# Attention scores on two 64-row tiles of TensorE, and projection pieces issued ahead of the scores

## The chip, the cores and the metric

The kernel runs on the 8 cores of one Trainium2 chip, one batch element of 2048 tokens on each core, with no exchange between the cores. The time is that of the slowest core, in microseconds (us) of the device. In every core TensorE (PE) multiplies matrices from SBUF into PSUM, VectorE (DVE) and ScalarE (ACT) work on SBUF and PSUM element by element, GpSimd (POOL) does the same on SBUF alone, and SyncE (SP) starts most DMA transfers.

## The reference

One transformer layer with attention and feed-forward in parallel, both on the same normalised input (`T, C, H, Dh, DF = 2048, 1024, 16, 64, 4096`):

```python
xn = _layernorm(x)
# attention
q = (xn @ wq_w.T + wq_b).reshape(B, T, H, Dh)      # k and v alike
scores = einsum('bthd,bshd->bhts', q, k) * Dh ** -0.5
scores = where(x[:, :, 0] != 0, scores, -inf)      # key mask
attn = softmax(scores, axis=-1)
out = einsum('bhts,bshd->bthd', attn, v).reshape(B, T, C) @ wo_w.T + wo_b
# feed-forward with fake-quantised activations and ternary weights
h = bit_linear(xn, w1)                             # act_quant, weight_quant
h = silu(depthwise_conv1d(h, conv_w, conv_b))      # 3 taps along the tokens
ffn = bit_linear(h, w2)
return x + out + ffn
```

The dimension over which a score is summed is 64 (one head), half of TensorE's 128 rows.

## The kernel before

There are three stretches. In the **head** (to about 75 us) the 16 token tiles of 128 rows are normalised, transposed and kept as `xnT`, and the first projections are made. In the **attention** (to about 608 us) there are 512 steps. Step `g = it * 16 + kc` belongs to a head pair `hp = it // 4`, a block of 512 queries `it % 4`, and a tile of 128 keys `kc`. The **rest** (to the end) is the output projection and the feed-forward; the change doesn't touch it.

What an attention step needs:

- *Scores* (`scores(g)`, L503, on TensorE): two matmuls of 512 columns, one for each head of the pair (`hh`). The stationary operand is the tile of keys `kTv`, 128 rows: the first head in rows 0 to 63, the second in rows 64 to 127. The moving operand is `qz`, the queries of the pair, twice: for `hh = 0` with zeros in rows 64 to 127, for `hh = 1` with zeros in rows 0 to 63. So each matmul goes over all 128 rows, and the zeros take the other head out. The two results go to two banks of `psS`. `psS` has two such pairs, so `scores(g)` waits until the exponential of step g - 2 has read its pair (`p_e`, L512).
- *Exponential* (`exps`, L418, on ScalarE): one activation of 128x1024 from `psS` to `probs` (5 buffers).
- *PV* (`pv(g)`, L525, on TensorE): eight matmuls of 65 columns, each with its own weights of 128x128 from `probs`, added up in `psV` over the 16 steps of a query block. After the last one VectorE normalises (`norm`, L644) into `cn`, and only then may the first PV of the next block start (`cn_w`, L533). For that reason the PVs of the first three steps of a block are issued late (`late`, L276).

Beside them TensorE makes the projections of the next head pairs, cut into *pieces*: a job `k` or `q` is 8 matmuls of 512 columns (L467, L476), a job `v` 8 of 256 columns (L483), `t` and `x` are 4 transposes each of 128 columns (L489, L495). The jobs share the two banks of `psQ`, and VectorE empties a bank after each job (`evac`, L598) before the next job in that bank may start (`pq_ev`, L459). For a `q` job VectorE writes both halves of `qz` in one instruction with a mask (L613).

`place_jobs` (L190) decides at which step each piece is issued, from due times, a capacity for each step (`cap_full`, `cap_less`), and the number of steps that a bank needs to be emptied (`evac_steps`). From the first placement and the assumed VectorE times (`evac_us`) a second table spreads VectorE's stream work (weight sums, activation quantisation, weight quantisation, `strm_task`) over the steps, and the jobs are then placed again.

On TensorE the order is written out by hand (L552 to L558): in step i first `scores(i + 1)`, then the pieces of step i, then the PVs that are due.

Of the kernel before, what the change touches and what calls it, by code (L numbers as in the profile page):

```python
# [9 lines left out]
F32 = mybir.dt.float32  # L10
# [26 lines left out]
def _build():  # L37
# [25 lines left out]
    def sem(name):  # L63
        if name not in semn:
            semn[name] = E(nc.semaphore(name))
            cnt[name] = 0
        return semn[name]
# [20 lines left out]
    nmr = E(nc.sbuf_tensor("nmr", [128, 16], F32))  # L88
    mvar = E(nc.sbuf_tensor("mvar", [128, 2 * 16], F32))
    mvv = mvar.ap().rearrange("p (t k) -> p t k", k=2)  # L90
    hmask = E(nc.sbuf_tensor("hmask", [128, 2], F32))
    ln_w = E(nc.sbuf_tensor("ln_w", [128, 4 * 4], F32))
    shc = E(nc.sbuf_tensor("shc", [128, 16], F32))
    bst = E(nc.sbuf_tensor("bst", [128, 2 * 12], F32))
# [23 lines left out]
    qbuf = A(nc.sbuf_tensor("qbuf", [128, 2 * 1024], BF16))  # L118
    kT = A(nc.sbuf_tensor("kroll", [128, 2 * 2048], BF16))
    kTv = kT.ap().rearrange("p (s t) -> p s t", s=2)  # L120
    qz = A(nc.sbuf_tensor("qz", [128, 4 * 1024], BF16))
    v_sb = A(nc.sbuf_tensor("v_sb", [128, NT * H * 65], BF16))
    v_v = v_sb.ap().rearrange("p (t h d) -> p t h d", t=NT, h=H)
    probs = A(nc.sbuf_tensor("probs", [128, NP * 1024], BF16))
# [36 lines left out]
    for n in range(NT):  # L161
# [2 lines left out]
    strm_items += [("gap", 0)] + [("z", ch) for ch in range(NW)]  # L164
    part_us = {"w": [1.2], "x": [0.9, 1.2, 0.5, 1.8], "m": [0.3], "gap": [14.0],
               "z": [0.8, 0.8, 0.9]}
    evac_us = {"k": 0.75, "q": 1.2, "v": 0.5, "t": 0.75, "x": 0.65, "m": 1.0}
    norm_us = 1.3

    n_pieces = {"k": 8, "q": 8, "v": 8, "t": 1, "x": 1, "m": 1}  # L170
    last_piece = {k: n - 1 for k, n in n_pieces.items()}
    piece_cost = {"k": 1.0, "q": 1.0, "v": 0.55, "t": 0.3, "x": 0.3, "m": 0.5}
    evac_steps = {"k": 2, "q": 3, "v": 2, "t": 2, "x": 2, "m": 2}
    cap_full = [1.2, 2.4, 2.4, 0.6, 0.6] + [1.8] * 11
    cap_less = [1.0, 2.0, 2.0, 0.4, 0.4] + [1.2] * 11
    due = {}
# [150 lines left out]
    WQST = 16 * (NW // 4)  # L327

    def a_gload(g):
        for h in range(2):  # L330
            for m in range(2):
                g.memset(hmask[64 * m:64 * m + 64, h:h + 1],
                         1.0 if h == m else 0.0).then_inc(sem("hmask"), 1)
        g.wait_ge(sem("hmask"), 4)
        g.wait_ge(sem("x_l1"), 16)
        g.dma_start(out=wv_sb[:, 0:2048], in_=wv_d[0]).then_inc(sem("wv_l0"), 16)
        gv = [0]

        def dep(instr):
            instr.then_inc(sem("gv"), 1)  # L340
            gv[0] += 1
            g.wait_ge(sem("gv"), gv[0])

        def rsqrt(p):
            i0, i1 = LNG[p]
            cols = slice(i0, i1)
            ve, y, a, b = (ln_w[:, 4 * k:4 * k + i1 - i0] for k in range(4))
            g.wait_ge(sem("ln_v"), i1)
            dep(g.tensor_scalar(ve, mvv[:, cols, 1], EPS, None, OP.add))
            dep(g.tensor_scalar(y.bitcast(I32), ve.bitcast(I32), -0.5, RSEED, OP.mult, OP.add))  # L350
            for r in range(3):
                dep(g.tensor_tensor(a, y, y, OP.mult))
                dep(g.tensor_tensor(b, a, ve, OP.mult))
                dep(g.tensor_scalar(a, b, -0.5, 1.5, OP.mult, OP.add))
                if r < 2:
                    dep(g.tensor_tensor(y, y, a, OP.mult))
            dep(g.tensor_tensor(rstd[:, cols], y, a, OP.mult))
            dep(g.tensor_scalar(negm[:, cols], mvv[:, cols, 0], -1.0, None, OP.mult))
            g.tensor_tensor(nmr[:, cols], negm[:, cols], rstd[:, cols],
                            OP.mult).then_inc(sem("ln_s"), 1)  # L360

        for p in range(len(LNG)):
            rsqrt(p)
            if p == 1:
                g.dma_start(out=wqk[:, 1024:2048], in_=wk_d[0]).then_inc(sem("wk_l0"), 16)
                g.dma_start(out=wqk[:, 0:1024], in_=wq_d[0]).then_inc(sem("wq_l0"), 16)
            if p == 2:
                for dst, src in [(bvc[:], bv_d[:]), (cws[:], cw_d[:]), (cbc[:], cb_d[:]),
                                 (cwe[:], cwe_d[:]), (identf[:], idf_d[:]),
                                 (ones128[:], ones128_d[:])]:  # L370
                    g.dma_start(out=dst, in_=src).then_inc(sem("cst"), 16)
        g.wait_ge(sem("ln_x"), NT - 2)
        g.dma_start(out=wqk[:, 3072:4096], in_=wk_d[1]).then_inc(sem("wk_l1"), 16)
        g.dma_start(out=wqk[:, 2048:3072], in_=wq_d[1]).then_inc(sem("wq_l1"), 16)
        for n in range(1, 4):
            g.dma_start(out=wv_sb[:, n * 2048:(n + 1) * 2048], in_=wv_d[n]).then_inc(
                sem(f"wv_l{n}"), 16)
        for hp in range(2, NHP):
            o = (hp % 2) * 2048
            g.wait_ge(sem("pq_pe"), jidx[("k", hp - 2, 3)] + 1)  # L380
            g.wait_ge(sem("pq_pe"), jidx[("q", 4 * (hp - 2) + 3, 0)] + 1)
            g.dma_start(out=wqk[:, o + 1024:o + 2048], in_=wk_d[hp]).then_inc(  # L382
                sem(f"wk_l{hp % 2}"), 16)
            g.dma_start(out=wqk[:, o:o + 1024], in_=wq_d[hp]).then_inc(
                sem(f"wq_l{hp % 2}"), 16)
# [53 lines left out]
    def a_tensor(t):  # L439
# [63 lines left out]
        def scores(g):  # L503
            it, kc = divmod(g, NT)
            hp = it // NQB
            if 1 <= g < HS:
                t.wait_ge(sem("p_e"), g)
            elif g == HS:
                t.wait_ge(sem("ln_e"), 2 * NT)
                t.wait_ge(sem("p_e"), HS)  # L510
            elif g > HS:
                t.wait_ge(sem("p_e"), g - 1)  # L512
            b = 0 if g < HS else g % 2
            if kc == 0:
                t.wait_ge(sem("pq_ev"), jidx[("q", it, 0)] + 1)
            if it % NQB == 0 and kc % 4 == 0:
                t.wait_ge(sem("pq_ev"), jidx[("k", hp, kc // 4)] + 1)
            for hh in range(2):
                mm = t.matmul(psS[:, b * 1024 + hh * 512:b * 1024 + (hh + 1) * 512],  # L519
                              kTv[:, hp % 2, kc * 128:(kc + 1) * 128],  # L520
                              qz[:, (it % 4) * 1024 + hh * 512:(it % 4) * 1024 + (hh + 1) * 512],
                              start=True, stop=True)
            mm.then_inc(sem("p_s"), 1)

# [17 lines left out]
        for i in range(NT + 1):  # L542
# [7 lines left out]
            if i >= 6:  # L550
                scores(i - 6)
        for i in range(HS, NSTEP):  # L552
            if i + 1 < NSTEP:
                scores(i + 1)
            for job, p in step_pieces[i]:
                piece(job, p)
            for g in pv_at[i]:
                pv(g)  # L558
        for g in pv_at[NSTEP]:
# [4 lines left out]
    def a_vector(v):  # L564
# [33 lines left out]
        def evac(job):  # L598
# [6 lines left out]
                v.tensor_scalar(kTv[:, a % 2, b * 512:(b + 1) * 512], ps, bkc[:, a:a + 1], None,  # L605
                                OP.add).then_inc(sem("pq_ev"), 1)
            elif kind == "q":
                hp, o = a // NQB, (a % 4) * 1024
                if a >= 4:
                    v.wait_ge(sem("p_s"), NT * (a - 3))  # L610
                if a == 0:
                    v.wait_ge(sem("hmask"), 4)
                v.scalar_tensor_tensor(  # L613
                    qz[:, o:o + 1024].rearrange("p (h t) -> p h t", h=2),
                    ps.unsqueeze(1).to_broadcast([128, 2, 512]), bqc[:, hp:hp + 1],
                    hmask[:].unsqueeze(2).to_broadcast([128, 2, 512]),
                    OP.add, OP.mult).then_inc(sem("pq_ev"), 1)
            elif kind == "v":
                ev = v.tensor_scalar(v_v[:, a, 4 * b:4 * b + 4, 0:64],  # L619
                                ps[:, 0:256].rearrange("p (h d) -> p h d", h=4),  # L620
# [725 lines left out]
```

## Time and profile before

| | us |
|---|---|
| median of 3 runs | 1143.16 (1141.48 to 1145.53) |
| span of the profiled execution, slowest core | 1140.7 (the 8 cores: 1134.3 to 1140.7) |
| TensorE busy in it | 1065.1 (93%) |
| VectorE busy | 860.1 (75%) |
| ScalarE busy | 823.6 (72%) |
| GpSimd busy | 239.2 (21%) |

The span runs from the first to the last instruction of the slowest core; it is the profiled execution's own time as far as the page gives one, and the median of the runs is 2.5 us above it. The duration of a matmul in the rows is the time until its result is modelled to be written. Matmuls are pipelined, so what one costs in a dense row is the distance from its start to the next start, not its duration. Where two starts lie 0.22 us apart and each took 0.38 us, TensorE gives 0.22 us to each.

### The profile page before, as it was taken

The page shows a single profiled execution, that of the slowest core. Times are in us where ns is not written, and L with a number is a line of the kernel's source. Part 1 is how long each engine was busy: PE and PEld are TensorE (multiplying, and loading weights), DVE is VectorE, ACT ScalarE, POOL GpSimd, SP SyncE. Part 2 cuts the span into 40 slices and gives each one's busy share as a digit, 9 for nine tenths or more (in the row PEclk, how much of TensorE's full clock was granted, in tenths as well). Part 3 has the DMA queues.
Part 4 walks back from the last instruction along what each step waited for, and adds up shares of the span by engine and source line. Part 5 has one row for each costly group of instructions (what it writes and reads, how often), then busy time and mean ns, then how long its engine had stood idle before and what let it go on. Part 6 is the DMA issues. An engine that isn't in the chain of part 4 may idle for free.

```text
span 1140.7 us, 28133 instructions; the slowest of 8 cores (1134.3 to 1140.7 us)
## 1 busy us (share of the span) xinstructions
PE 1065.1 (93%) x8975; PEld 585.8 (51%) x9138; DVE 860.1 (75%) x1311; ACT 823.6 (72%) x1142; POOL 239.2 (21%) x266
## 2 busy tenths in 40 slices
PE   2789999999999999999889999999999999999998
PEld 1456565565666666565555444434444444444443
DVE  6648888988858888888814777867777777778866
ACT  3789888888999999999996655566666666566200
POOL 3300000000000000000030223233333333332684
PEclk9899999999999999999999999999999999999999
DMA  8666557565626757756480544573444444443352
GB/s 223 196 129 175 180 177 198 184 185 185 187 52 173 204 161 179 206 173 192 146 190 31 168 153 158 164 252 112 148 148 148 149 148 148 149 148 112 111 185 93
DMA packets 84059, 183.05 MB, mean 160 GB/s; under 512 B 24816, under 2 KB 28944, under 8 KB 83920
## 3 DMA queue, kind: packets, MB, share of 16 engines
q1 hardware_dynamic: 79248, 172.52, 49.0%
q0 software_dynamic: 4240, 8.69, 5.1%
q8 instruction: 80, 1.31, 0.5%
q14 instruction: 59, 0.48, 0.2%
q10 hardware_dynamic: 432, 0.04, 0.0%
HBM read 164.44 MB, written 25.17 MB: 166 GB/s over the span
## 4 chain that ended last, share of the span: by engine, by line
PE 72%; ACT 11%; issue 6%; DVE 6%; DMA 3%; POOL 1%; SPq 0%; ACTq 0%; DVEq 0%; another core or an unknown queue 0%; POOLq 0%
PE psC L940 17%; PE psA L958 16%; PE psS L519 12%; ACT probs L423 10%; PE psV L536 7%; PE psA L926 5%; PE psQ L467 4%; PE psQ L483 4%; PE psQ L476 3%; PE psC L958 2%; DMA xhead<-x 1%; DVE wsum L665 1%; DVE amw L1105 1%; PE psS L451 1%; PE psQ L495 1%
## 5 line engine op out<-in xcount | busy, mean ns | idle before, releaser
L423 ACT ACTIVATE probs<-psS 128x1024 bf16<-128x1024 f32 x512 | 506.3, 1023 | 42.4 <-PE psS L519 27.0
L519 PE MATMUL psS<-qz,kroll 128*128 128x512 bf16 x919 | 281.6, 378 | 17.2 <-ACT probs L423 7.0
L940 PE MATMUL psC<-xqT,w1q_sb 128*128 128x512 bf16 x986 | 237.4, 379 | 2.0
L536 PEld LDWEIGHTS psV<-v_sb,probs 128*128 128x128 bf16 x4096 | 185.0, 97 | 80.3 <-issue 4.1
L958 PE MATMUL psA<-w2q_sb,hq 128*128 128x512 fp8e4 x896 | 214.0, 381 | 8.8 <-DVE hq L1131 6.3
L844 POOL TENSOR_TENSOR h_act<-h_act,shb_sb 128x512 f32<-128x512 f32 x128 | 165.5, 1298 | 226.2 <-DVE hq L1131 199.8
L536 PE MATMUL psV<-v_sb,probs 128*128 128x65 bf16 x4096 | 199.5, 193 | 3.0 <-DVE cn L654 1.9
L940 PEld LDWEIGHTS psC<-xqT,w1q_sb 128*128 128x128 fp8e4 x1024 | 98.7, 98 | 115.4 <-issue 1.0
L1089 DVE SCALAR_TENSOR_TENSOR u_sb<-psC,cws,u_sb 128x511 f32<-128x511 f32 x128 | 95.8, 749 | 79.3 <-ACT u_sb L869 58.0
L958 PEld LDWEIGHTS psA<-w2q_sb,hq 128*128 128x128 bf16 x896 | 87.2, 98 | 117.3 <-issue 15.4
L863 ACT ACTIVATE u_sb<-psC,edge,cws 128x1 f32<-128x1 f32 x96 | 33.8, 352 | 125.8 <-PE psC L940 125.8
L869 ACT ACTIVATE u_sb<-psC,cws 128x511 f32<-128x511 f32 (+1 forms) x128 | 87.3, 682 | 28.1 <-PE psX L950 28.1
L1092 DVE SCALAR_TENSOR_TENSOR u_sb<-psC,cws,u_sb 128x511 f32<-128x511 f32 x128 | 96.0, 750 | 13.3
L1131 DVE TENSOR_SCALAR hq<-h_act,meff,meffneg 128x512 bf16<-128x512 f32 x128 | 87.6, 691 | 21.0 <-POOL h_act L844 13.4
L886 ACT ACTIVATE h_act<-u_sb,cbc 128x512 f32<-128x512 f32 x128 | 92.2, 720 | 0.0
L519 PEld LDWEIGHTS psS<-qz,kroll 128*128 128x128 bf16 x1024 | 67.9, 98 | 36.5 <-issue 31.5
L483 PE MATMUL psQ<-wv_sb,xnT 128*128 128x256 bf16 x512 | 81.9, 275 | 1.6 <-ACT xnT L413 0.7
L382 POOL DMA_DIRECT2D wqk<-wk_t x6 | 3.2, 531 | 379.7 <-PE psQ L476 379.7
L467 PE MATMUL psQ<-xnT,wqk 128*128 128x512 bf16 x251 | 78.6, 385 | 3.1 <-DVE v_sb L619 2.5
L895 ACT ACTIVATE ab<-h_act 128x512 f32<-128x512 f32 x128 | 80.0, 626 | 0.1
L476 PE MATMUL psQ<-xnT,wqk 128*128 128x512 bf16 x247 | 78.2, 378 | 0.8 <-DVE xqT L633 0.4
L665 DVE TENSOR_REDUCE wsum<-strm 128x1 f32<-128x1024 f32 x64 | 76.2, 1210 | 1.6 <-DMA strm<-w_t 1.6
(106 smaller groups left out, 1026.6 us busy)
## 6 DMA issues: line engine op xcount, KB each, us to landing
strm<-w_t SPq DMA_DIRECT2D x128, 512.0 KB, 4.6
w2q_sb<-w2q_stage SPq DMA_DIRECT2D x112, 256.0 KB, 2.7
w1q_sb<-w1q_stage SPq DMA_DIRECT2D x64, 256.0 KB, 3.0
xhead<-x SPq DMA_DIRECT2D x16, 512.0 KB, 6.8
strm<-x SPq DMA_DIRECT2D x16, 512.0 KB, 5.1
xarea<-x SPq DMA_DIRECT2D x16, 512.0 KB, 6.2
res_stage<-xarea SPq DMA_DIRECT2D x16, 512.0 KB, 3.2
xarea<-res_stage SPq DMA_DIRECT2D x16, 512.0 KB, 5.7
```

The lines of the kernel that those rows point to most:

```text
L423: s.activation(out=probs[:, (i % NP) * 1024:(i % NP + 1) * 1024], in_=psS[:, b * 1024:(b + 1) * 1024], func=AF.Exp, scale=0.125, bias=-B0) ...
L467: mm = t.matmul(ps, wqk[:, o:o + 128], xnTv[:, p, b * 512:(b + 1) * 512], start=(p == 0), stop=(p == 7))
L476: mm = t.matmul(ps, wqk[:, o:o + 128], xnTv[:, p, qb * 512:(qb + 1) * 512], start=(p == 0), stop=(p == 7))
L483: mm = t.matmul(ps[:, 0:256], xnTv[:, p, a * 128:(a + 1) * 128], wv_sb[:, b * 2048 + p * 256:b * 2048 + (p + 1) * 256], start=(p == 0), st ...
L519: mm = t.matmul(psS[:, b * 1024 + hh * 512:b * 1024 + (hh + 1) * 512], kTv[:, hp % 2, kc * 128:(kc + 1) * 128], qz[:, (it % 4) * 1024 + hh ...
L536: mm = t.matmul(psV[:, hh * 512 + qt * 65:hh * 512 + (qt + 1) * 65], probs[:, o:o + 128], v_v[:, kc, 2 * hp + hh, :], start=(kc == 0 and q ...
L844: g.tensor_tensor(h_unit(r), h_unit(r), shb_unit(r), OP.mult).then_inc(sem("f_qa"), 1)
L886: s.activation(out=h_act[:, o:o + 512], in_=u_sb[:, (g % 3) * 512:(g % 3 + 1) * 512], func=AF.Silu, bias=cbc[:, jc:jc + 1]).then_inc(sem(" ...
L940: mm = t.matmul(mbank(g), w1q_sb[:, o + cc * 256:o + cc * 256 + 128], xqTv[:, cc, tb * 512:tb * 512 + 512], start=(cc == 0), stop=(cc == N ...
L958: return t.matmul(gbank(k, j), hq[:, o:o + 128], w2q_sb[:, w:w + 512], start=(jc == 0), stop=(jc == NJC - 1))
L1089: v.scalar_tensor_tensor(ua[:, 1:512], ps[:, 0:511], cws[:, jc * 3:jc * 3 + 1], ua[:, 1:512], OP.mult, OP.add).then_inc(sem("f_o2"), 1)
L1092: v.scalar_tensor_tensor(ua[:, 0:511], ps[:, 1:512], cws[:, jc * 3 + 2:jc * 3 + 3], ua[:, 0:511], OP.mult, OP.add).then_inc(sem("f_cv"), 1)
```

## The change

Four things change:

1. `qz` (4 x 1024 columns, with zeros) becomes `qT` (4 x 512 columns, without). The two matmuls of a step's scores take 64 rows each: rows 0 to 63 for the first head, rows 64 to 127 for the second, of keys and of queries.
2. VectorE empties a `q` job with a plain `tensor_scalar` of 512 columns in place of the masked 1024 columns; `hmask` and its memsets on GpSimd go.
3. The planner's numbers for a `q` job are 0.75 in place of 1.2 (VectorE's time) and 2 in place of 3 steps until its bank is free. Of the 502 steps from the tenth on, 181 get other pieces and 97 other stream work.
4. In TensorE's loop the pieces of step i are issued before `scores(i + 1)`, not after.

```diff
-    evac_us = {"k": 0.75, "q": 1.2, "v": 0.5, "t": 0.75, "x": 0.65, "m": 1.0}
+    evac_us = {"k": 0.75, "q": 0.75, "v": 0.5, "t": 0.75, "x": 0.65, "m": 1.0}
...
-    evac_steps = {"k": 2, "q": 3, "v": 2, "t": 2, "x": 2, "m": 2}
+    evac_steps = {"k": 2, "q": 2, "v": 2, "t": 2, "x": 2, "m": 2}
...
             for hh in range(2):
+                rows = slice(hh * 64, (hh + 1) * 64)
                 mm = t.matmul(psS[:, b * 1024 + hh * 512:b * 1024 + (hh + 1) * 512],
-                              kTv[:, hp % 2, kc * 128:(kc + 1) * 128],
-                              qz[:, (it % 4) * 1024 + hh * 512:(it % 4) * 1024 + (hh + 1) * 512],
+                              kTv[rows, hp % 2, kc * 128:(kc + 1) * 128],
+                              qT[rows, (it % 4) * 512:(it % 4 + 1) * 512],
                               start=True, stop=True)
...
         for i in range(HS, NSTEP):
+            for job, p in step_pieces[i]:
+                piece(job, p)
             if i + 1 < NSTEP:
                 scores(i + 1)
-            for job, p in step_pieces[i]:
-                piece(job, p)
             for g in pv_at[i]:
                 pv(g)
...
-                v.scalar_tensor_tensor(
-                    qz[:, o:o + 1024].rearrange("p (h t) -> p h t", h=2),
-                    ps.unsqueeze(1).to_broadcast([128, 2, 512]), bqc[:, hp:hp + 1],
-                    hmask[:].unsqueeze(2).to_broadcast([128, 2, 512]),
-                    OP.add, OP.mult).then_inc(sem("pq_ev"), 1)
+                v.tensor_scalar(qT[:, o:o + 512], ps, bqc[:, hp:hp + 1], None,
+                                OP.add).then_inc(sem("pq_ev"), 1)
```

TensorE's order at the start of the second query block, steps 16 to 21, before. `psS` rows are scores, `psQ` rows pieces of the job for the keys of the next head pair, `psV` rows PVs.

```order
76 L519 MATMUL psS<-qz,kroll 128x512 x2
77 L467 MATMUL psQ<-xnT,wqk 128x512 x2
78 L519 MATMUL psS<-qz,kroll 128x512 x2
79 L467 MATMUL psQ<-xnT,wqk 128x512 x2
80 L519 MATMUL psS<-qz,kroll 128x512 x2
81 L467 MATMUL psQ<-xnT,wqk 128x512
82 L536 MATMUL psV<-v_sb,probs 128x65 x16
83 L519 MATMUL psS<-qz,kroll 128x512 x2
84 L467 MATMUL psQ<-xnT,wqk 128x512
85 L536 MATMUL psV<-v_sb,probs 128x65 x16
```

The same place after the change:

```order
76 L461 MATMUL psQ<-xnT,wqk 128x512 x2
77 L514 MATMUL psS<-qT,kroll 128x512 x2
78 L461 MATMUL psQ<-xnT,wqk 128x512 x2
79 L514 MATMUL psS<-qT,kroll 128x512 x2
80 L461 MATMUL psQ<-xnT,wqk 128x512
81 L514 MATMUL psS<-qT,kroll 128x512 x2
82 L531 MATMUL psV<-v_sb,probs 128x65 x16
83 L461 MATMUL psQ<-xnT,wqk 128x512
84 L514 MATMUL psS<-qT,kroll 128x512 x2
85 L531 MATMUL psV<-v_sb,probs 128x65 x16
```

Each piece has moved ahead of one pair of score matmuls. Between two pairs there stand the same instructions, PVs and then pieces in place of pieces and then PVs; after the first two PVs of a block (row 82) a piece now stands between them and the next scores.

On VectorE, the place of the sixth `q` job, before (L613) and after (L606):

```order
126 L665 TENSOR_REDUCE wsum<-strm 128x1 x2
127 L633 CAST xqT<-psQ 128x4x128
128 L613 SCALAR_TENSOR_TENSOR qz<-psQ,bqc,hmask 128x1024
129 L671 TENSOR_SCALAR strm<-strm,negm,rstd 128x1024
130 L649 RECIPROCAL rden<-psV 128x8
131 L654 TENSOR_TENSOR cn<-psV,rden 128x4x64 x2
132 L675 TENSOR_REDUCE tiny<-strm 128x1
```

```order
126 L655 TENSOR_REDUCE wsum<-strm 128x1 x2
127 L623 CAST xqT<-psQ 128x4x128
128 L661 TENSOR_SCALAR strm<-strm,negm,rstd 128x1024
129 L606 TENSOR_SCALAR qT<-psQ,bqc 128x512
130 L665 TENSOR_REDUCE tiny<-strm 128x1
131 L639 RECIPROCAL rden<-psV 128x8
132 L644 TENSOR_TENSOR cn<-psV,rden 128x4x64 x2
```

The emptying of the `q` job is half as wide, and the stream work around it has moved by one instruction: a reduction now stands ahead of the normalisation in this block.

## Rows read from the trace of the kernel before

**Rows 1.** The page, part 1: busy time, share of the span, instructions.

```profile
PE 1065.1 (93%) x8975; PEld 585.8 (51%) x9138; DVE 860.1 (75%) x1311; ACT 823.6 (72%) x1142; POOL 239.2 (21%) x266
```

**Rows 2.** The page, part 4: the chain that ended last, by engine, by line.

```profile
PE 72%; ACT 11%; issue 6%; DVE 6%; DMA 3%; POOL 1%; SPq 0%; ACTq 0%; DVEq 0%; another core or an unknown queue 0%; POOLq 0%
PE psC L940 17%; PE psA L958 16%; PE psS L519 12%; ACT probs L423 10%; PE psV L536 7%; PE psA L926 5%; PE psQ L467 4%; PE psQ L483 4%; PE psQ L476 3%; PE psC L958 2%; DMA xhead<-x 1%; DVE wsum L665 1%; DVE amw L1105 1%; PE psS L451 1%; PE psQ L495 1%
```

**Rows 3.** Busy time by stretch: PE, PEld, DVE, ACT, POOL, clock, DMA, GB/s.

```profile
76.40:490.20 413.80, 400.27 (x4735) 253.43 (x4823) 344.97 (x513) 380.83 (x383) 6.35 (x12) 1.00 0.63 176
490.20:608.00 117.80, 106.47 (x1278) 64.66 (x1297) 72.38 (x110) 115.15 (x119) 11.52 (x11) 1.00 0.60 162
76.40:320.00 243.60, 233.16 (x2762) 147.22 (x2813) 211.34 (x307) 219.21 (x221) 3.18 (x6) 1.00 0.62 183
320.00:490.20 170.20, 167.11 (x1976) 106.22 (x2012) 133.63 (x206) 161.62 (x162) 3.17 (x6) 1.00 0.64 166
```

**Rows 4.** Weight loads by line, 76.4 to 608.4 us: one for each matmul.

```profile
L536 PEld LDWEIGHTS psV<-v_sb,probs 128*128 128x128 bf16 x4024 | 182.1, 97 | 80.0 <-issue 4.1
L519 PEld LDWEIGHTS psS<-qz,kroll 128*128 128x128 bf16 x1000 | 65.6, 98 | 35.8 <-issue 31.3
L483 PEld LDWEIGHTS psQ<-wv_sb,xnT 128*128 128x128 bf16 x384 | 36.2, 97 | 26.0 <-issue 0.7
L476 PEld LDWEIGHTS psQ<-xnT,wqk 128*128 128x128 bf16 x240 | 22.6, 97 | 25.5 <-issue 1.6
L467 PEld LDWEIGHTS psQ<-xnT,wqk 128*128 128x128 bf16 x224 | 20.9, 97 | 27.8 <-issue 7.4
L489 PEld LDWEIGHTS psQ<-identb_s,cn 128*128 128x128 bf16 x124 | 9.2, 97 | 7.9 <-issue 1.6
L495 PEld LDWEIGHTS psQ<-identb_s,qbuf 128*128 128x128 bf16 x128 | 9.0, 97 | 10.5 <-issue 5.8
```

**Rows 5.** Timeline of TensorE, one dense step: start, us, what.

```profile
250.73 0.38 PE L519 MATMUL psS<-qz,kroll 128*128 128x512 bf16 x1
250.95 0.49 PE L483 MATMUL psQ<-wv_sb,xnT 128*128 128x256 bf16 x3
251.27 0.41 PE L536 MATMUL psV<-v_sb,probs 128*128 128x65 bf16 x8
251.51 0.60 PE L519 MATMUL psS<-qz,kroll 128*128 128x512 bf16 x2
251.95 0.60 PE L483 MATMUL psQ<-wv_sb,xnT 128*128 128x256 bf16 x4
```

**Rows 6.** Timeline of ScalarE, the last two rows of exponentials.

```profile
561.39 30.89 ACT L423 ACTIVATE probs<-psS 128x1024 bf16<-128x1024 f32 x32 [0.16 <-PE psS L519]
592.62 15.33 ACT L423 ACTIVATE probs<-psS 128x1024 bf16<-128x1024 f32 x16 [0.34 <-PE psV L536]
```

**Rows 7.** Timeline at the start of a query block: DVE, PE, ACT.

```profile
121.18 0.20 DVE L649 RECIPROCAL rden<-psV 128x8 f32<-128x8 f32 x1
122.06 0.86 PE L536 MATMUL psV<-v_sb,probs 128*128 128x65 bf16 x16 [0.78 <-DVE cn L654]
123.51 3.08 ACT L423 ACTIVATE probs<-psS 128x1024 bf16<-128x1024 f32 x3 [1.27 <-PE psS L519]
```

**Rows 8.** Groups of instructions by line: count, busy us, mean ns, idle before.

```profile
L519 PE MATMUL psS<-qz,kroll 128*128 128x512 bf16 x919 | 281.6, 378 | 17.2 <-ACT probs L423 7.0 <-issue 2.7
L536 PE MATMUL psV<-v_sb,probs 128*128 128x65 bf16 x4096 | 199.5, 193 | 3.0 <-DVE cn L654 1.9 <-ACT probs L423 0.5
L613 DVE SCALAR_TENSOR_TENSOR qz<-psQ,bqc,hmask 128x1024 bf16<-128x1024 f32 x32 | 41.0, 1282 | 22.7 <-PE psQ L476 21.9 <-remote 0.7
L605 DVE TENSOR_SCALAR kroll<-psQ,bkc 128x512 bf16<-128x512 f32 x32 | 24.0, 749 | 20.0 <-PE psQ L467 19.3 <-remote 0.6
```

**Rows 9.** Timeline, a first weight load after a pause and its matmul.

```profile
585.73 0.13 PEld L519 LDWEIGHTS psS<-qz,kroll 128*128 128x128 bf16 x2 [0.24 <-issue]
585.76 0.59 PE L519 MATMUL psS<-qz,kroll 128*128 128x512 bf16 x2
```

More of the change, by code:

```diff
@@ L90, in _build @@
     mvv = mvar.ap().rearrange("p (t k) -> p t k", k=2)
-    hmask = E(nc.sbuf_tensor("hmask", [128, 2], F32))
     ln_w = E(nc.sbuf_tensor("ln_w", [128, 4 * 4], F32))
@@ L120, in _build @@
     kTv = kT.ap().rearrange("p (s t) -> p s t", s=2)
-    qz = A(nc.sbuf_tensor("qz", [128, 4 * 1024], BF16))
+    qT = A(nc.sbuf_tensor("qT", [128, 4 * 512], BF16))
     v_sb = A(nc.sbuf_tensor("v_sb", [128, NT * H * 65], BF16))
@@ L329, in a_gload @@
     def a_gload(g):
[L330 to L334, printed above, removed]
         g.wait_ge(sem("x_l1"), 16)
@@ L607, in evac @@
             elif kind == "q":
-                hp, o = a // NQB, (a % 4) * 1024
+                hp, o = a // NQB, (a % 4) * 512
                 if a >= 4:
                     v.wait_ge(sem("p_s"), NT * (a - 3))
-                if a == 0:
-                    v.wait_ge(sem("hmask"), 4)
-                v.scalar_tensor_tensor(
-                    qz[:, o:o + 1024].rearrange("p (h t) -> p h t", h=2),
-                    ps.unsqueeze(1).to_broadcast([128, 2, 512]), bqc[:, hp:hp + 1],
-                    hmask[:].unsqueeze(2).to_broadcast([128, 2, 512]),
-                    OP.add, OP.mult).then_inc(sem("pq_ev"), 1)
+                v.tensor_scalar(qT[:, o:o + 512], ps, bqc[:, hp:hp + 1], None,
+                                OP.add).then_inc(sem("pq_ev"), 1)
             elif kind == "v":
```

## The prediction, made before the changed kernel was run

> **What bounds the kernel now.** I read the shares of the page first, then its chain, then the attention in stretches, and last the dense timelines. TensorE is busy 93% of the span [rows 1] and makes up 72% of the chain, with scores at 12%, the exponential at 10% and PV at 7% [rows 2]. The output projection and the feed-forward behind 608 us are not touched, so only the attention counts, and there the bound changes on the way.
>
> The attention ran its last 502 steps from 76.4 to 608 us. Up to 490.2 us there are 383 exponentials in 413.8 us, 1.080 us a step; behind that 119 in 117.8 us, 0.990 a step [rows 3]. ScalarE alone could go faster: 32 exponentials in 30.89 us, the last lasting 1.02, are (30.89 - 1.02) / 31 = 0.9635 us a step, and the last 16 give 0.954 [rows 6]. So ScalarE bounds the last stretch, nearly, and not the first.
>
> TensorE's step, from starts: the scores take 251.95 - 251.51 = 0.44 us, one matmul of 512 columns 0.22, one of 256 columns 0.107 (0.32 for three), the eight of PV 251.51 - 251.27 = 0.24, or 0.03 each [rows 5]. Scores and PV make 0.68. The pieces are 464 of 512 columns, 384 of 256 and 252 of 128 (I take a quarter of 0.22, 0.055) [rows 4]: 102 + 41 + 14 = 157 us. With 502 x 0.68 = 341 that is 498 of the 531.6 us. The planner puts 78 of the wide pieces and 28 of the 128-column transposes into the 119 last steps. So a step of the first 383 has 85 + 41 + 12 = 138 us / 383 = 0.36 of pieces, 1.04 in all against 1.080 measured: TensorE is the bound there, with 0.04 a step lost. The last 119 need 0.84. What is lost is mostly VectorE's doing: at the start of a block PV waited 0.78 us for `cn`, because the normalisation began only at 121.18, and the exponential then starved for 1.27 us [rows 7]. VectorE is busy 211.3 of 243.6 us up to 320 us and 133.6 of 170.2 behind it [rows 3].
>
> **The change part by part.**
>
> *Two tiles.* 1004 score matmuls in this stretch keep 512 columns and lose half of their rows. The trace has no matmul on fewer than 128 rows, so both what two tiles give and what changing the tile shape costs must be bounded. What they can give: if both run side by side, the scores take 0.22 in place of 0.44, 0.22 less a step; if in turn, nothing. What the change of shape costs: every step now goes from 128 rows to 64 and back, twice a step whatever the order of pieces. Below, it costs nothing. Above, the first matmul of a shape waits until the last of the other has left the array: a 512-column matmul is in flight 378 ns and gives way after 220, a 65-column one 193 and 30 [rows 5, 8], so 0.16 us behind each, and then its weight load is not hidden either, 0.03 from load to matmul after a pause [rows 9]. That is 2 x (0.16 + 0.03) = 0.38 us a step.
>
> I take tiles side by side, and the upper cost: matmuls of one shape overlap because each new one follows through the same rows, and what the rows show of "in flight" is the only measured size for a stop between shapes. Scores then take 0.22 + 0.38 = 0.60, against 0.44: 0.16 more a step.
>
> The Trainium skill ("TensorEngine Tiling (Array Packing)", Key Properties) says that changing the tiling mode, not just the tile, drains TensorE. It gives no time; the trace has no such switch, so no row bears it out. It speaks against this change. By it alone any sum between the two bounds would do.
>
> The sum for the first 383 steps: 1.04 + 0.16 = 1.20 us. VectorE needs 344.97 / 383 = 0.90 a step and ScalarE 0.96, both well below, so I let the lost 0.04 go: VectorE catches up under the longer step. 383 x 1.20 = 460 us against 413.8: +46. For the rest, the planner's pieces come to 0.29 us a step in steps 394 to 425 and 0.21 in 426 to 457 (its pieces times the prices above), then little: 32 x (0.84 + 0.29) + 32 x (0.84 + 0.21) + 55 x 0.9635 = 36 + 34 + 53 = 123 against 117.8: +5. In the last 55 steps TensorE needs 0.84 + 0.07 at most, under ScalarE's 0.96, and the first stop of a step falls into TensorE's wait. Ten steps of the head add at most 10 x 0.16 = 2, and TensorE has pauses there; I take 0.
>
> *Emptying `q`.* 32 instructions go from 1282 ns to the 749 of the same shape of `k` [rows 8]: 17 us off VectorE, 30 of the 32 in the attention. Under a step of 1.20 it hides behind TensorE entirely, 0. If VectorE sets the pace it is worth up to its 0.53 x 30 = 16 us; that end belongs to the second case below. `hmask` and its four small memsets at the start are off every path, 0.
>
> *Planner and order.* The same pieces, moved by steps; the asserts keep the due times. Each piece stands one pair of scores earlier, so it may meet a bank that VectorE has not emptied, and then the scores queue behind it. And where PV waits late for `cn` [rows 7], a piece of up to 0.22 us now stands between that PV and the scores on which ScalarE starves. 31 block starts x 0.22 = 7 us is the upper end. Moving pieces ahead of a score that would wait anyway gains, where TensorE is early, up to the same size. With TensorE as the bound neither counts: 0, with -7 and +7 kept for the range. No DMA is added or moved past a wait; the weight loads on GpSimd's queue wait for jobs as before.
>
> Sum: 1140.7 + 46 + 5 = 1192 of span; the runs stand 2.5 above: 1194. If the second tile's load isn't hidden by the first tile's matmul, that is 0.03 x 447 = 13 more, 1207. I take 1196.
>
> **The rivals.**
>
> *The stop is cheap (faster).* With the lower bound the scores take 0.22 and a step of TensorE 0.82, and ScalarE and VectorE set the pace. ScalarE's floor is 502 x 0.9635 = 484 us, 48 below now. It won't be reached: VectorE's 211.3 us up to 320 us are 0.96 a step, less 7 of shorter `q`, 0.92 against 0.9635, in order and with waits, so starved block starts stay. I take 1.03, 0.98 and 0.97 a step for the three stretches: 228 + 159 + 115 = 502, 30 less: 1114. If the stop costs only half, 0.19 in all, scores take 0.41 and the step loses 0.03 of 1.08: 383 x 0.03 = 12 less, 1131. For it: TensorE is the bound, and ScalarE and VectorE leave it 0.12. Against it: everything hangs on a stop below 0.22 a step; from there on the sign turns.
>
> The Trainium skill ("TensorE: Matmul & The Clock Gate", Part 3) says that matmuls on different row groups run concurrently, starting about 4 ns apart, and that a weight load for another row group is pulled ahead. That is the gain of this rival; the page prices bursts on one tile shape. No row here shows either.
>
> *The tiles run in turn.* With stops: scores 0.44 + 0.38, a step 1.42, 383 x 1.42 = 544, +130, and about +25 behind it: 1298. Without stops: no change in TensorE's sum, VectorE's 16 us hidden mostly: 1141. Against both: the two go to different rows and different banks.
>
> *Only the order costs.* If tiles and stops cancel, the piece behind a late PV decides: +7, 1150, from 0.02 us a step on.
>
> **How the numbers follow.** Full stops at both switches, tiles side by side: 0.50, at 1180 to 1212. Tiles in turn with stops 0.04. Order alone 0.02. Cheap or half stops 0.35, at 1110 to 1138. Cancelling, or in turn without stops, 0.09. A measurement here tells about 0.3%, 3.4 us, from no change. Slower 0.56, same 0.09, faster 0.35. Most likely 1196, with 1180 to 1212 as that case's own range; for 8 in 10 the range must take in the faster case: 1112 to 1215. It leaves out 0.04 above for tiles in turn, and a little at each end.
>
> **What would show it.** In the new profile the score pair should start together, not 0.22 apart (side by side), the first PV or piece should start some 0.4 us behind them and not 0.22 (the stop), and the first score matmul about 0.2 behind the last PV or piece where ScalarE isn't waited for. There should be about 18 fewer exponentials in each 200 us (167 against 185) before step 394, with ScalarE idle for scores at almost every step and VectorE waiting for jobs. The prediction is wrong if score pairs stand within 0.3 us of what follows: then ScalarE's rows run on at 0.96 and the attention ends before 590 us. If they stand 0.22 apart as now, the tiles run in turn.

## The result, and the profile after

| | before | after |
|---|---|---|
| median of the runs (18 each, side by side) | 1142.69 us | 1136.1 us |
| ratio of the times | | 0.9942, 95% interval 0.9928 to 0.9956 |
| span of the profiled execution, slowest core | 1140.7 us | 1131.9 us |

The change makes the kernel faster, by 0.58% or 6.6 us. The forecast was 1196 us, 53 slower than before; its range (1112 to 1215) held the time. Now and then an execution on the 8 cores is some per cent longer, with a lower granted clock on the cores of one die; such ones are in the medians and left out of all ratios.

The page after, parts 1, 4 and 5, where they answer to [rows 1, 2, 8]:

```profile
PE 1052.6 (93%) x9014; PEld 517.4 (46%) x9138; DVE 845.4 (75%) x1311; ACT 816.6 (72%) x1142; POOL 239.1 (21%) x262
...
PE 65%; ACT 19%; issue 7%; DVE 6%; DMA 1%; POOL 1%; ACTq 0%; SPq 0%; DVEq 0%; another core or an unknown queue 0%; POOLq 0%
...
L514 PE MATMUL psS<-qT,kroll 64*128 64x512 bf16 x1024 | 200.0, 386 | 22.4 <-ACT probs L417 14.7
L531 PE MATMUL psV<-v_sb,probs 128*128 128x65 bf16 x4096 | 205.5, 195 | 0.9 <-ACT probs L417 0.7
```

The scores keep TensorE busy 200 us and not 282, yet its whole busy time falls by 12.5 us only. A busy row counts a matmul until its end is modelled, overlaps and all, so neither number says what the scores cost. The chain has moved to ScalarE (11% before, 19% now, 17% at the exponential). So one has to look at starts. The timeline of TensorE after (core 0: start, us, what, and in brackets the idle time before), two dense steps:

```profile
251.97 0.39 PE L514 MATMUL psS<-qT,kroll 64*128 64x512 bf16 x2
...
252.28 0.30 PEld L531 LDWEIGHTS psV<-v_sb,probs 128*128 128x128 bf16 x8 [0.23 <-issue]
252.29 0.42 PE L531 MATMUL psV<-v_sb,probs 128*128 128x65 bf16 x8
...
252.54 0.59 PE L461 MATMUL psQ<-xnT,wqk 128*128 128x512 bf16 x2
...
253.07 0.39 PE L514 MATMUL psS<-qT,kroll 64*128 64x512 bf16 x2
```

Four things are to be seen, against [rows 5]:

- *The tiles run side by side.* Two matmuls of 386 ns together last 0.39 us. The record starts of the two lie 3 ns apart at the median (505 pairs between 76 and 600 us of core 3), where the padded pairs lay 215 ns apart.
- *Leaving the tiles costs 0.10 us.* From the pair (251.97) to the first PV (252.29) are 0.32 us; a 512-column matmul in one shape gives way after 0.22. Over core 3 the median is 318 ns against 215 (here and below of distances between starts, 76 to 600 us).
- *The weight load stops too.* The first PV's weights are loaded at 252.28, not at the start of the pair; PEld idles 0.23 us. Before, the load of a next matmul ran under the one in front of it.
- *Entering them costs 0.10 us too.* Two pieces of 512 columns from 252.54 give 0.53 us to the next pair, 253.07, where 0.44 would do. Over core 3, medians: 311 ns from a last wide piece (215 before), 127 ns from a last PV in the kernels with the old order (30 before).

So a pair costs TensorE 0.097 + 0.003 + 0.318 = 0.42 us. By the same medians the padded pair cost 0.215 + 0.215 = 0.43 (0.44 in [rows 5]), so 0.012 us is gained. The pair is ready 0.21 us earlier once it has started, which matters where ScalarE waits for it.

Cores differ by a few us in the head, so I compare one core (3) over the same exponentials: from the 11th (the 76 us of the prediction) to the 233rd, to the 395th, to the last. Stretches of before, and then of after: length, PE, PEld, DVE, ACT, POOL, clock, DMA, GB/s.

```profile
76.10:319.80 243.70, 237.05 (x2826) 147.88 (x2825) 212.00 (x308) 220.02 (x223) 3.52 (x7) 1.00 0.62 183
319.80:490.00 170.20, 170.04 (x2010) 105.94 (x2008) 133.72 (x208) 161.49 (x164) 2.82 (x6) 1.00 0.62 166
490.00:605.70 115.70, 108.15 (x1285) 63.88 (x1281) 71.52 (x108) 113.13 (x119) 11.52 (x11) 1.00 0.61 165
```

```profile
75.10:315.00 239.90, 234.06 (x2837) 116.95 (x2836) 206.10 (x309) 218.54 (x222) 4.23 (x8) 1.00 0.64 185
315.00:484.40 169.40, 166.71 (x2006) 81.50 (x2003) 128.39 (x207) 158.82 (x163) 2.11 (x4) 1.00 0.67 166
484.40:598.00 113.60, 101.97 (x1280) 52.01 (x1277) 68.41 (x108) 110.53 (x118) 11.67 (x11) 0.98 0.63 168
```

3.8 us come in the first stretch, 0.8 in the second, 2.1 in the last: 6.7 in all, the 6.6 of the medians. VectorE is 6 us shorter in the first. That sum hides larger terms of both signs, as the experiments show.

### The profile page after: what moved, and what is told of

It reads as the page before. It is cut to its first block, busy times and chain, and to the rows that moved or that the text cites. A ratio compares the mean times of both kernels' runs of the same rounds, so it can differ in the third digit from the quotient of the medians.

```text
span 1131.9 us, 28166 instructions; the slowest of 8 cores (1128.2 to 1131.9 us)
## 1 busy us (share of the span) xinstructions
PE 1052.6 (93%) x9014; PEld 517.4 (46%) x9138; DVE 845.4 (75%) x1311; ACT 816.6 (72%) x1142; POOL 239.1 (21%) x262
## 4 chain that ended last, share of the span: by engine, by line
PE 65%; ACT 19%; issue 7%; DVE 6%; DMA 1%; POOL 1%; ACTq 0%; SPq 0%; DVEq 0%; another core or an unknown queue 0%; POOLq 0%
ACT probs L417 17%; PE psC L930 17%; PE psA L948 16%; PE psV L531 8%; PE psS L514 7%; PE psA L916 5%; PE psQ L477 4%; PE psQ L461 2%; PE psC L948 2%; DMA xhead<-x 1%; PE psQ L470 1%; DVE wsum L655 1%; DVE amw L1095 1%; PE psS L445 1%; DVE xarea L1138 1%
## 5 line engine op out<-in xcount | busy, mean ns | idle before, releaser
L417 ACT ACTIVATE probs<-psS 128x1024 bf16<-128x1024 f32 x512 | 499.5, 1027 | 40.6 <-PE psS L514 26.0
L514 PE MATMUL psS<-qT,kroll 64*128 64x512 bf16 x1024 | 200.0, 386 | 22.4 <-ACT probs L417 14.7
L531 PE MATMUL psV<-v_sb,probs 128*128 128x65 bf16 x4096 | 205.5, 195 | 0.9 <-ACT probs L417 0.7
L531 PEld LDWEIGHTS psV<-v_sb,probs 128*128 128x128 bf16 x4096 | 151.1, 98 | 101.9 <-issue 101.3
L514 PEld LDWEIGHTS psS<-qT,kroll 64*128 64x128 bf16 x1024 | 51.3, 92 | 155.8 <-issue 151.5
L655 DVE TENSOR_REDUCE wsum<-strm 128x1 f32<-128x1024 f32 x64 | 76.4, 1209 | 0.0
L1095 DVE TENSOR_TENSOR amw<-amw,ab 128x1024 f32<-128x1024 f32 x60 | 74.3, 1238 | 0.0
L461 PE MATMUL psQ<-xnT,wqk 128*128 128x512 bf16 x218 | 68.3, 386 | 2.4 <-ACT probs L417 0.6
```

The costliest lines, as they stand in the source:

```text
L417: s.activation(out=probs[:, (i % NP) * 1024:(i % NP + 1) * 1024], in_=psS[:, b * 1024:(b + 1) * 1024], func=AF.Exp, scale=0.125, bias=-B0) ...
L461: mm = t.matmul(ps, wqk[:, o:o + 128], xnTv[:, p, b * 512:(b + 1) * 512], start=(p == 0), stop=(p == 7))
L531: mm = t.matmul(psV[:, hh * 512 + qt * 65:hh * 512 + (qt + 1) * 65], probs[:, o:o + 128], v_v[:, kc, 2 * hp + hh, :], start=(kc == 0 and q ...
L655: v.reduce_sum(wsum[:, n:n + 1], strm_slot((kind, n)), axis=AX, apply_absolute_value=True).then_inc(sem("sm_done"), 1)
```

## The experiments

All ratios are to the kernel before, measured beside each run, with 95% intervals. Stretches are those of core 3 where no core is named; in the first one the cores of a kernel differ by up to 2.4 us, in the last kernel below by 5.6.

**The order alone.** Padded scores, old planner numbers:

```diff
         for i in range(HS, NSTEP):
+            for job, p in step_pieces[i]:
+                piece(job, p)
             if i + 1 < NSTEP:
                 scores(i + 1)
-            for job, p in step_pieces[i]:
-                piece(job, p)
             for g in pv_at[i]:
                 pv(g)
```

> The kernel before with only the order changed: pieces ahead of the scores, padded queries, full 128-row scores, old planner numbers. Theory T (the tiles give the gain: a pair of scores costs 0.22 and two stops of 0.10 = 0.42 instead of 0.44, and is ready earlier): order is worth nothing, ratio to before 0.998 to 1.002. Rival O (the order gives the gain, because a piece fills TensorE's wait for the exponential): ratio 0.994 or lower. Rival P (a piece behind a late PV holds up the scores): 31 block starts x up to 0.22 us, ratio 1.003 to 1.006.

Measured: 1150.2 us, 1.0055 (1.0035 to 1.0074). The order loses 6 us. All three stretches are longer: 245.2, 172.8, 117.7 us. Theory T (order worth nothing) and rival O (order gives the gain) both fall; the size is that of rival P, which says nothing yet on its mechanism. The middle stretch shows one. There TensorE never waited over 0.15 us for the exponential before, and with the new order it waits 3.3 us in ten waits, once in each block of queries, always in front of the scores of the block's fifth step (kc = 4). The changed kernel has the same ten waits, 2.7 us on each of its 8 cores. One of them on core 3:

```profile
325.94 0.39 PE L514 MATMUL psS<-qT,kroll 64*128 64x512 bf16 x2
...
326.26 0.39 PE L470 MATMUL psQ<-xnT,wqk 128*128 128x512 bf16 x1
...
326.86 0.39 PE L514 MATMUL psS<-qT,kroll 64*128 64x512 bf16 x2 [0.20 <-ACT probs L417]
```

A single piece stands between two pairs of scores, in rows 79 to 81 of the order after the change. So it isn't the case, as the remark under those rows has it, that the same instructions stand between two pairs: in front of kc = 4 the new order has the few pieces of step 3 behind the PVs of step 2, of which there are none.

**The tiles alone.** The masked emptying stays; each matmul takes its 64 rows of the padded queries:

```diff
-                              kTv[:, hp % 2, kc * 128:(kc + 1) * 128],
-                              qz[:, (it % 4) * 1024 + hh * 512:(it % 4) * 1024 + (hh + 1) * 512],
+                              kTv[rows, hp % 2, kc * 128:(kc + 1) * 128],
+                              qz[rows, (it % 4) * 1024 + hh * 512:(it % 4) * 1024 + (hh + 1) * 512],
```

> The kernel before with only the two 64-row tiles: the queries are still written twice with zeros by the masked 1282 ns instruction, but each score matmul takes 64 rows of keys and queries. Old order, old planner. Theory T: ratio 0.994 to 0.997; pairs start together, PV or piece 0.32 us behind. Rival O (order) or rival V (VectorE's shorter emptying of the query job gives it): ratio 0.999 to 1.002.

Measured: 1136.17 us, 0.9933 (0.9907 to 0.996). The tiles give 7.6 us by themselves. Its stretches:

```profile
77.10:320.10 243.00, 233.39 (x2825) 137.00 (x2824) 211.88 (x308) 218.74 (x223) 3.44 (x7) 1.00 0.62 184
320.10:486.50 166.40, 166.24 (x2009) 96.94 (x2007) 133.68 (x207) 158.99 (x164) 2.92 (x6) 1.00 0.69 169
486.50:598.30 111.80, 102.06 (x1284) 56.39 (x1283) 71.53 (x108) 109.60 (x118) 11.51 (x11) 0.98 0.66 171
```

Little is gained where VectorE is busy 212 of 243 us (0.7 us on core 3, 1.7 by the medians of the 8 cores), and 3.8 and 3.9 us behind it. In the middle stretch TensorE's busy time fills it as before (166.24 of 166.4).

**Tiles, plain emptying, new planner, old order.** The changed kernel with its loop turned back.

> The changed kernel with the old order (scores first, then pieces), so tiles, plain emptying and new planner numbers. Theory T: as the changed kernel, ratio to before 0.993 to 0.996. Rival O: 0.999 to 1.001. If order helps only where the pair is short, this is slower than the changed kernel by 2 to 4 us.

Measured: 1127.49 us, 0.9865 (0.9845 to 0.9884), clear of the changed kernel's 0.9928 to 0.9956. This version beats both. Its stretches:

```profile
76.20:313.50 237.30, 232.36 (x2829) 136.75 (x2828) 205.33 (x308) 217.89 (x223) 4.21 (x8) 1.00 0.68 188
313.50:479.90 166.40, 166.24 (x2004) 96.78 (x2002) 128.20 (x206) 158.81 (x163) 2.56 (x4) 1.00 0.65 169
479.90:592.00 112.10, 102.18 (x1285) 56.35 (x1283) 68.89 (x108) 109.78 (x119) 11.68 (x11) 0.98 0.65 170
```

Against the tiles alone it is 5.7 us shorter in the first stretch, where VectorE has 6.6 us less to do, and the same behind it.

**One tile.** The changed kernel with both score matmuls on rows 0 to 63; the second head's scores are the first head's.

```diff
-                rows = slice(hh * 64, (hh + 1) * 64)
+                rows = slice(0, 64)
```

> The changed kernel with both score matmuls of a pair on rows 0 to 63 (so the second head's scores are computed from the first head's rows): the stops between shapes stay, what is taken away is only that the two run side by side. If side by side is worth 0.22 us and a stop 0.10 us each, a pair costs 0.64 us, TensorE's step in the first 383 goes from about 1.03 to 1.25, and the time rises by 383 x 0.19 + 5 to 15 us for the rest = 75 to 90 us, ratio 1.065 to 1.08. If the stop is really part of the pair's start (the second tile's load) and not of the change of shape, the rise is smaller, 40 to 60 us.

Measured: 1248.27 us, 1.0821 (1.079 to 1.0852). By the ratios that is 100 us over the changed kernel; I expected 75 to 90. Its timeline (core 3):

```profile
250.41 0.60 PE L514 MATMUL psS<-qT,kroll 64*128 64x512 bf16 x2
...
250.94 0.54 PEld L531 LDWEIGHTS psV<-v_sb,probs 128*128 128x128 bf16 x16 [0.42 <-issue]
250.94 0.66 PE L531 MATMUL psV<-v_sb,probs 128*128 128x65 bf16 x16
```

The pair lasts 0.60 and gives way after 0.53 us, 0.21 more than on two tiles. Side by side is what pays for the stops. The three stretches of core 3 are 279.1, 200.7 and 135.0 us, so 39, 31 and 21 us longer than the changed kernel's. The first two, at full clock, come to 70.5 us, which the expected 383 x 0.19 = 73 nearly meets: the loss is 0.18 and 0.19 us a step. In the middle stretch that is the 0.21 less the waits for the exponential, which are gone. What I had too small is the rest, 5 to 15 us. There the granted clock was 0.93 on core 3: it fell to the lower level at 672 us, in the last blocks without pieces, and came back at 696.

**Four stops.** Tiles in the old order, with a matmul of 128 rows and one column between the two of a pair. Its column is written over by the second.

```diff
+                if hh == 1:
+                    t.matmul(psS[:, b * 1024 + 512:b * 1024 + 513],
+                             kTv[:, hp % 2, kc * 128:(kc + 1) * 128],
+                             qT[:, (it % 4) * 512:(it % 4) * 512 + 1],
+                             start=True, stop=True)
```

> Tiles in the old order, with one extra matmul of 128 rows and one column between the two score matmuls (its result is overwritten by the second). That makes four changes of shape a step in place of two, and the tiles run in turn. From the starts in the traces a change costs 0.10 us: a pair should take 0.10 + 0.22 + 0.10 + 0.03 + 0.10 + 0.22 + 0.10 = 0.87 against 0.42 us, start to start 0.32 from the first tile to the extra matmul and 0.13 from there to the second; with TensorE the bound nearly everywhere the time rises by 0.45 x 500 = 200 to 225 us over the tiles with the old order. If the stop belongs to the waits at the scores and not to the shape, the extra pair of changes is free and the rise is that of tiles in turn, 95 to 115 us.

Measured: 1795.84 us, beyond every expectation, and the cores say why:

```profile
core 1: 1337.4 us, clock 0.977
core 2: 1339.7 us, clock 0.975
core 3: 1792.0 us, clock 0.669
```

Cores 1, 2 and 4 took 1337 to 1340 us, the other five 1788 to 1792. On those the granted clock fell to 0.5, the lower of the two levels (1.2 GHz), at about 82 us and stayed there to the end of the attention. The other three test the price of a stop, as long as they kept the clock, and core 1 kept it up to 753 us. Timeline of core 1:

```profile
251.59 0.39 PE L519 MATMUL psS<-qT,kroll 64*128 64x512 bf16 x1
...
251.90 0.18 PE L515 MATMUL psS<-qT,kroll 128*128 128x1 bf16 x1
...
252.01 0.39 PE L519 MATMUL psS<-qT,kroll 64*128 64x512 bf16 x1
...
252.33 0.11 PEld L470 LDWEIGHTS psQ<-xnT,wqk 128*128 128x128 bf16 x2 [0.23 <-issue]
```

Tile to extra matmul 0.31, extra to tile 0.11, tile to piece 0.32: with 0.10 ahead of the first, 0.84 in place of 0.42. What comes of it, from the 233rd exponential of core 1 to the 395th and to the last:

```profile
402.40:636.60 234.20, 234.20 (x2166) 126.24 (x2164) 130.39 (x207) 166.06 (x163) 2.33 (x4) 1.00 0.48 120
636.60:803.00 166.40, 165.29 (x1399) 81.53 (x1398) 68.75 (x108) 119.81 (x117) 11.56 (x11) 0.85 0.42 115
```

The middle stretch is 234.2 us against 166.4 on core 3 with two stops, 0.42 us a step, just what the starts say (0.45 was expected). The spans of the three cores are 212 to 219 us above those of the same cores with two stops (1120 to 1126). That this lies inside the expected 200 to 225 is in part luck, for in the last stretch the clock was at 0.85: these cores too fell to the lower level, from 753 to 808 us. The rival (an extra pair of changes is free, 95 to 115 us) falls. The stop belongs to the change of shape, in both directions.

**Old planner numbers**, with tiles, plain emptying, old order: `evac_us` of q back to 1.2, `evac_steps` to 3.

> Tiles, plain emptying of the query job, old order, and the old planner numbers (1.2 us and 3 steps for a query job). If VectorE's 17 us are what the step from tiles alone (0.9933) to tiles with emptying and planner (0.9865) is made of: ratio 0.986 to 0.989. If the planner's numbers are: 0.992 to 0.995.

Measured: 1129.61 us, 0.9891 (0.9868 to 0.9915). The intervals of this and of the new numbers overlap. Its stretches on core 3 are 239.1, 166.4 and 110.4 us. So of the 5.7 us in the first 3.9 is the shorter emptying and 1.8 the planner; by the medians of the 8 cores (242.0, 239.3, 237.2) it is 2.7 and 2.1. Both expectations on the cause were half right.

**Capacity tables one step later**, in the changed kernel:

```diff
-    cap_full = [1.2, 2.4, 2.4, 0.6, 0.6] + [1.8] * 11
-    cap_less = [1.0, 2.0, 2.0, 0.4, 0.4] + [1.2] * 11
+    cap_full = [1.8, 1.2, 2.4, 2.4, 0.6, 0.6] + [1.8] * 10
+    cap_less = [1.2, 1.0, 2.0, 2.0, 0.4, 0.4] + [1.2] * 10
```

> The changed kernel, new order kept, with the planner's capacity tables moved one step later (1.8, 1.2, 2.4, 2.4, 0.6, 0.6, then 1.8; the same for the later table). Theory C (the order costs time because the table keeps pieces out of steps 3 and 4, and with pieces ahead of the scores it is the pieces of the next step, 5, that stand with step 4's sixteen PVs between two pairs of scores): the loss goes, ratio to before 0.986 to 0.989, as with the old order. Rival W (a piece that waits for its bank holds up the scores behind it, wherever it stands) or rival G (pieces ahead of scores lose in every step alike): ratio stays 0.992 to 0.996.

Measured: 1134.31 us, 0.9932 (0.9909 to 0.9955). Theory C, as put, falls: the loss doesn't go. The stretches of core 3 (239.1, 169.3, 111.3) are 3.2 us shorter than the changed kernel's, mostly in the last, where that core's clock now stayed at 1.00; by the medians of the cores that kept the clock (521.6 and 519.3 in all) it is 2.4 us. The middle stretch, 169.4 before the shift and 169.3 with it, doesn't move. Two things cancel there. The ten waits in front of kc = 4, 2.7 us, are all gone, so the theory was right on them. But the shifted tables also place 14 more pieces in this stretch, 10 of 512 columns and 4 of 128 (392 `psQ` matmuls on core 3, not 378), and 10 fewer in the last: 10 x 0.215 + 4 x 0.055 = 2.4 us of work moved into the stretch that TensorE bounds. So the shift is no clean test of the waits.

**The same with padded scores.**

> The kernel before with the new order (as the run with the order alone, 1.0055) and the planner's capacity tables moved one step later. With the tiles this removed most of TensorE's waits for the exponential in front of scores, and took 3 to 4 us off the attention of undisturbed cores, half of what the order costs there; the other half went with PV matmuls that start 30 ns and not 29 ns apart behind a pair on tiles, which padded scores do not show. Theory: with padded scores the whole loss is waits, so ratio 0.999 to 1.002. Rival: the order costs something else as well that the tables don't reach, ratio 1.003 to 1.0055.

Measured: 1145.72 us, 1.0018 (1.0002 to 1.0033), against 1.0055 with the order alone (1.0035 to 1.0074). Most of the loss is gone, not all of it, and the interval spans both expectations. Here too the ten waits of the middle stretch are gone, and here too ten more wide pieces stand in it. Who waited for whom, core 3, 75 to 605 us (us, times, longest us), in the kernel before, with the order alone, and with the tables shifted:

```profile
ACT probs L423 <- PE psS L519: 21.5, 50, 2.5
...
PE psS L519 <- ACT probs L423: 5.1, 16, 0.8
```

```profile
ACT probs L423 <- PE psS L519: 25.0, 69, 2.5
PE psS L519 <- ACT probs L423: 14.9, 52, 0.8
```

```profile
ACT probs L423 <- PE psS L519: 19.9, 54, 2.5
PE psS L519 <- ACT probs L423: 8.2, 32, 0.8
```

With the new order both engines wait for each other more: TensorE stands 9.8 us more in front of scores for the exponential. The tables were made for the old order. They leave little room (0.6) in steps 3 and 4, which have sixteen PVs each, while steps 1 and 2 have none. Between two score pairs the old order puts the pieces and PVs of one step, the new one the PVs of one step and the pieces of the next. That is why kc = 4 waits. The shift takes 6.7 of the 9.8 us away.

**Room for the normalisation**: `norm_us = 2.6` in place of 1.3, in the version with the old order.

> Tiles, plain emptying, new planner, old order, and norm_us 2.6 in place of 1.3, so that less stream work is placed at the step in which VectorE normalises a block. Theory N (in steps 16 to 240 the late normalisation costs 0.3 us a block, the exponential of step 5 comes 1.26 us after the one before and not 0.96): 3 to 4 us faster than with 1.3, ratio to before 0.982 to 0.985. Rival: VectorE's whole work is the limit there, and room at one step is taken from others: no change, 0.986 to 0.988.

Measured: 1135.68 us, 0.9943 (0.9922 to 0.9965). With 1.3 the ratio was 0.9865, so this is slower, not faster. The first stretch takes 241.8 us on core 0, and it takes 246.3 on core 3, one of three on which the clock also fell for a while (at 192 us, just after TensorE had waited 3.1 us for a bank of `psQ`):

```profile
77.00:323.30 246.30, 234.36 (x2829) 137.23 (x2828) 204.99 (x308) 217.97 (x222) 4.41 (x8) 0.99 0.60 180
```

VectorE's work is the same 205 us, and the other stretches don't change (166.3, 111.0). So it is where the stream work stands that costs, not how much of it there is, and the planner's sums don't see it. Theory N falls, the rival too, for it expected no change. The traces show what collides: in this stretch TensorE waits 5.4 to 9.9 us, depending on the core, for banks of `psQ` that VectorE has not emptied, against 3.0 to 3.2 with 1.3. The longest wait on core 3, those 3.1 us, was for a `k` job whose emptying came on VectorE behind stream work that was itself waiting for its DMA (2.2 and 1.0 us).

## Why the prediction was wrong

The terms on core 3, from the 11th to the last exponential, in the order in which the kernels add them. In the second, fourth and fifth row its last stretch stands at clock 0.98, which is worth about 1.3 us:

| | us | change |
|---|---|---|
| before | 529.6 | |
| tiles | 521.2 | -8.4 |
| plain emptying | 515.9 | -5.3 |
| new planner numbers | 515.8 | -0.1 (1.8 less in the first stretch, 1.7 more in the last, at clock 0.98) |
| new order (the changed kernel) | 522.9 | +7.1 |

*The step that failed is the size of the stop.* The prediction took the upper bound, "2 x (0.16 + 0.03) = 0.38 us a step", from the time a matmul is in flight. It measured 0.10 at each switch, 0.20 a step, weight load included. What a stop waits for is thus not the whole 378 - 215 = 163 ns for which the records show a matmul in flight behind its last column. Which part of the 0.10 us is the array running empty and which the load that can't be hidden stays open, for no run takes one away without the other. The sign hung on that number, and the prediction said so: it turned at 0.22 a step. Between two bounds with the turning point about in the middle, "the only measured size" was no reason to sit on one of them.

The Trainium skill ("TensorEngine Tiling (Array Packing)", Key Properties) says that a change of tiling mode drains TensorE. The traces agree, with 0.10 us at 2.4 GHz, which the page doesn't price. The Trainium skill ("TensorE: Matmul & The Clock Gate", Part 3) has matmuls on different row groups start about 4 ns apart; here they start 3 ns apart.

*Tiles side by side* was right. Scores then take 0.42 us, which is nearly the prediction's half-stop case (0.41). It put that at 1131 with a loss of 0.03 from each of the 383 steps. That 1136 came out close to it is luck, for it is the sum of terms of both signs that the case didn't have. The sum over the pair's own starts gives 0.012 x 383 = 5 us, and even that is taken back: with tiles the matmuls behind a pair follow each other more slowly. In the middle stretch of core 3, with the old order, wide pieces stand 222 ns apart in the mean and not 215, and those of 256 columns 113 and not 109; with transposes and PVs that is 2.0 us in sum. No run shows why. So of the 8.4 measured nearly nothing is throughput. A pair is complete 0.21 us sooner after it starts, and that is what pays: in front of scores the starts of the middle stretch stood 4.6 us in sum beyond their medians before, in many waits under 0.15 us, and 0.8 with the tiles. In the last stretch, which ScalarE bounds, the step falls from 0.99 to 0.95. I had left this latency out.

*Emptying `q`* was put at 0 with "up to 16 us" where VectorE sets the pace. It is worth 3.9 us in the first stretch on core 3 (2.7 by the medians of the cores) and nothing in the second; in the last, the clock accounts for most of the 1.4. So VectorE does set part of the pace up to 320 us, at 87% busy.

*The order* was put at 0 with -7 and +7. It is +7.1 with tiles and +6 by the padded pair's interval. The 7 us matches only in size. The mechanism was another: the prediction had a piece hold up the scores behind a late PV, and in the middle stretch, where the loss can be read, it is the other way round. The scores of kc = 4 come too early, because a single piece stands in front of them, and TensorE waits there for the exponential: 2.7 of the 2.9 us that the order costs in this stretch with tiles, and all of the 2.6 us with padded scores. In the last stretch such waits rise from 8.7 to 10.4 us. In the first they make 0.7 of 2.6 us, and what makes the rest stays open. PV matmuls directly behind a pair on tiles follow each other in 30 rather than 29 ns at the median, about 2 us over the middle stretch. That is no reason for the loss, though the last expectation above takes it for half of it: with the old order the pieces stand behind the pair and are slower by the same 2.0 us.

*That the lost 0.04 us would vanish under longer steps* wasn't tested at 1.20, since no kernel here had such steps.

## What to carry to other kernels

Where the sign of a forecast turns between two bounds, say so and put the forecast near the turning point unless a row speaks for one side. Two matmuls on separate row tiles run together, but each change of shape costs about 0.10 us of TensorE, before the pair and behind it: a pair of 512 columns gains 0.2 us of latency and next to nothing of throughput. Since it saves one matmul's 0.215 us and pays 0.20, shorter pairs would lose by this sum, which is an estimate; no run had any. A table that spreads work over steps belongs to the order in which the steps are issued; when it is moved, count what work it moves between stretches, for that can hide what it mends. Changes that each look harmless should be run apart: here tiles, emptying and planner gave 15 us and the order took 7 to 9 back.

## What the runs showed of the hardware

Two effects on the granted clock were unexpected. The first: with tiles, most cores (six of eight in the changed kernel) have a short stretch at the lower level of 1.2 GHz near 585 us, in the last blocks of queries, where there are no pieces left and TensorE waits for the exponential. Core 3 has one, and its last stretch of attention stands at 0.98 (above). Core 6 has none there:

```profile
484.40:598.00 113.60, 99.92 (x1279) 51.78 (x1290) 68.55 (x108) 111.59 (x119) 11.69 (x11) 1.00 0.64 168
```

From the 395th exponential to the last core 6 takes 112.4 us and core 3 113.7. In the kernel before no core has such a stretch. So 1.3 us is given back there. Between 583 and 593 us TensorE is busy 7.9 of 10 us on core 3, whose clock fell, and 7.7 on core 6, whose clock didn't; its single waits for the exponential on core 3 are 0.2 to 0.5 us. That tiles leave TensorE more idle time in these blocks is seen; that this is what brings the clock down is argued, for busy time alone doesn't tell the two cores apart.

The second is the kernel with four stops. On five of eight cores the clock fell as the dense part of the attention began, and TensorE never won it back in 1180 us. In the three other executions six, seven and six cores took 1788 to 1795 us, and not the same ones each time. Core 3 at the fall, and core 1, which ran the same instructions and kept its clock up to 753 us:

```profile
76.00:82.00 6.00, 5.36 (x41) 2.70 (x40) 4.69 (x6) 3.07 (x4) 0.00 (x0) 0.98 0.76 168
82.00:84.00 2.00, 2.00 (x13) 0.94 (x11) 0.00 (x0) 0.92 (x1) 0.00 (x0) 0.50 0.72 166
```

```profile
76.00:82.00 6.00, 5.36 (x46) 2.57 (x44) 4.26 (x6) 3.99 (x4) 0.00 (x0) 1.00 0.46 137
82.00:84.00 2.00, 2.00 (x20) 1.03 (x19) 0.00 (x0) 1.41 (x2) 0.00 (x0) 1.00 0.90 301
```

The busy rows show both at 5.36 of 6 us before and full after. What they count as busy includes the stops, so it doesn't tell a TensorE at work from one that is being emptied at each switch. In the traces with two stops a step the clock falls in the dense part only on the cores named above with more room for the normalisation, and comes back within a few us. That the stops are what kept the clock down is argued from this, not shown.
